# Split-precision query, key and value projections in the last attention of a four-layer kernel

## The chip, the cores and the metric

The kernel runs on one core of one Trainium2 chip. The metric is the device time of one execution in microseconds (us): the median of the runs shown. One further execution was recorded by the profiler; its own time stands in the table below, beside its span from the first to the last instruction.

## What is computed

The program is four layers of "modulated layer norm, then attention, then feed-forward" on 16 batches of 256 tokens by 256 features. Only the last attention is touched. Its reference, cut to what matters:

```python
qkv = x @ w_qkv                              # x: [tokens, 256], w_qkv: [256, 768]
q, k, v = jnp.split(qkv, 3, axis=-1)
q, k = elu(q) + 1, elu(k) + 1                # per head; 16 heads of 16
running_kv   = decay_scan(k * v, decay)      # s_t = decay * s_(t-1) + x_t, over the tokens
running_ksum = decay_scan(k, decay)
den = clip(sum(q * running_ksum, over the head), 1e-6)
out = (q * running_kv / den) @ w_out
```

`x` is the modulated layer norm of the residual stream, and `out`, multiplied by a gate, is added to that stream. Inputs and outputs are 32-bit floats.

## The kernel before

The program has eight stages, an attention and a feed-forward for each of four layers. Each stage walks over the 16 batches in "slots". In slot `i` each engine does a fixed, hand-written list of steps on batch `i` and on its neighbours: steps that prepare run on `i + 1` or `i + 2` (the helper `ahead`), steps that finish run on `i - 1` or `i - 2`. Each engine executes its list strictly in the order of the code, and semaphores (one per named step, `s.q`, `s.h` and so on) tie the engines together. The helper `slots` writes out the first and last slots and puts the middle ones into a hardware loop of two slots per turn.

The layer norm takes five steps: `ln_stats` (VectorE, L476 to L481), `ln_rstd` (GpSimd, L488 and L490), `ln_apply` (VectorE, L497), `ln_transpose` (TensorE, L507) and `modulate` (ScalarE, L517, which writes `hT[b.par]`, the input of the stage, from PSUM). `gated` (VectorE, L533) multiplies a stage's output by its gate, and `add_to_x` (GpSimd, L538) adds it to the residual `X`.

In the last attention the lists of slot `i` are:

- TensorE (`l3a_tensor`): after `h(i)`, the query and key projections of batch `i` (`project`, L1175: two output halves times two input halves, a stationary 128 by 128 weight tile against 256 columns of `hT`); the denominators of `i - 1` (L1187); the value projection of `i` (L1175); the transpose for `i + 1` (L507); the output product of `i - 2` (L1207); the transpose of the widened reciprocals of `i - 1` (`wide_T`, L1197).
- ScalarE (`l3a_scalar`): Relu and Exp of the query product and of the key product (L1237, L1238), the copy of the value product (`l3_v`, L1255), `widen(i - 1)` (L1244), `modulate(i + 1)`.
- VectorE (`l3a_vector`): statistics of `i + 2`, `ln_apply(i + 1)`, the features of `q` and `k` (L1270), the scan of `k` (L1290), the reciprocal of the denominators of `i - 1` (L1278, L1280), `gated(i - 2)` after the output product of `i - 2`, the scan of `k * v` (L1301), the division of `i - 1` (L1309).
- GpSimd (`l3a_pool`): `ln_rstd(i + 2)`, `kv` (L1331), `qs` (L1336), `num` after the second scan (L1340), `add_to_x(i - 2)`.
- SyncE loads each batch's gate, and in slot 1 of a stage the weights of the stage after it (L2490).

A 32-bit product of 128 by 128 by 256 appears as two matmul records in the trace. The first feed-forward (`l0f_tensor`) and the second one already multiply with high and low parts: the helper `matmul3` issues three products (high by high, high by low, low by high) in the 32-bit format with a rounded mantissa that the code calls `F32R`, and each of them is one record (L1020). `plain_pool` is the GpSimd list of the third layer's two stages; in slot `i` it does `ln_rstd(i + 2)` and `add_to_x(i - 1)`.

Of the kernel before, what the change touches and what calls it, by code (L numbers as in the profile page):

```python
# [212 lines left out]
def build(nc, ins, y_out, first=0, last=8):  # L213
    ctx = ExitStack()
    with ctx:
# [5 lines left out]
        def sb(name, shape, dt=F32, stack=ctx):  # L221
# [20 lines left out]
                        "num": 1, "qs": 1, "den_ps": 1, "clip": 1, "rden": 1, "wide": 1, "wide_ps": 1, "o": 1,  # L242
                        "y_ps": 1},
            "L3_ffn": {"p_ps": 1, "htok_ps": 1, "hsq": 1, "sq": 1, "mx": 1, "ht": 1, "n_ps": 1, "zr": 3, "z": 1, "zT_ps": 1,
# [14 lines left out]
        def ga_loaded(pl, b):  # L259
# [45 lines left out]
                                                    "we_hi", "we_lo", "lut_step", "f_ps", "f_step", "f_set", "a_zero", "a_wo", "a_dot", "a_exp", "a_lam",  # L305
                                                    "a_pad", "a_one")}

# [138 lines left out]
        l3_den = sb("l3_den", [P, TT, HEADS], F32, work)  # L446
        l3_wide = sb("l3_wide", [P, TT, D], F32, work)
        work.close()

# [202 lines left out]
        def bank(i, rows=P):  # L652
            return PS[0:rows, i, :]
# [512 lines left out]
        def l3a_tensor(pe, pl, s):  # L1166
            psum_free(pe, pl)
            pe.wait_ge(w_in[6], 16 * len(weights[6]))

            def project(b, n, done, free):  # L1170
                if (b - 1).ok:
                    pe.wait_ge(*free(b - 1))
                for m in range(KH):
                    for kh in range(KH):
                        last_ = pe.matmul(bank(1 + n)[:, m * T:(m + 1) * T],  # L1175
                                          l3_wqkv[:, kh, n * D + m * P:n * D + (m + 1) * P],
                                          hT[b.par][:, kh, :], start=kh == 0, stop=kh == 1)
                last_.then_inc(done.sem, 1)
# [32 lines left out]
            def slot(i):  # L1211
                if i.ok:
                    pe.wait_ge(*s.h(i))
                    project(i, 0, s.q_ps, s.q)
                    project(i, 1, s.k_ps, s.k)
                if (i - 1).ok:
                    denominators(i - 1)
                if i.ok:
                    project(i, 2, s.hfree, s.v)
                ahead(ln_transpose, pe, pl, i, 1)  # L1220
                if (i - 2).ok:
                    out(i - 2)
                if (i - 1).ok:
                    wide_T(i - 1)
# [3 lines left out]
        def l3a_scalar(act, pl, s):  # L1228
# [11 lines left out]
            def widen(b):  # L1240
                act.wait_ge(*s.rden(b))
                if (b - 1).ok:
# [3 lines left out]
                               ACT.Copy).then_inc(s.wide.sem, 1)  # L1246

            def slot(i):
                if i.ok:
                    elu_parts(i, 0, s.q_ps, s.eq)  # L1250
                    elu_parts(i, 1, s.k_ps, s.ek)
                    act.wait_ge(*s.hfree(i))
                    if (i - 1).ok:
                        act.wait_ge(*s.kv(i - 1))
                    act.activation(l3_v[:, :], bank(3), ACT.Copy).then_inc(s.v.sem, 1)  # L1255
                if (i - 1).ok:
                    widen(i - 1)
                ahead(modulate, act, pl, i, 1)

# [60 lines left out]
        def l3a_pool(pool, pl, s):  # L1320
            memory_free(pool, pl)

            def slot(i):
                ahead(ln_rstd, pool, pl, i, 2)
                if i.ok:
# [12 lines left out]
                    if (b - 2).ok:  # L1338
                        pool.wait_ge(*s.y_ps(b - 2))
                    pool.tensor_tensor(l3_num[b.par][:, :, :], l3_qk[0][:, :, :], l3_skv[:, :, :], ALU.mult).then_inc(s.num.sem, 1)  # L1340
                if (i - 2).ok:
                    add_to_x(pool, pl, s, i - 2)
# [1079 lines left out]
        def plain_pool(pool, pl, s):  # L2422
# [3 lines left out]
            def slot(i):  # L2426
                ahead(ln_rstd, pool, pl, i, 2)
                if (i - 1).ok:
                    add_to_x(pool, pl, s, i - 1)

            slots(pool, slot, -2, (4, 14), B)
# [127 lines left out]
```

## Time and profile before

| | |
|---|---|
| median of 3 runs | 2160.86 us (2156.38 to 2165.47) |
| the profiled execution | 2160.2 us, of which the span is 2158.4 us |
| busy, whole span | TensorE 1859.6 us (86%), VectorE 1373.9 us (64%), GpSimd 895.4 us (41%), ScalarE 747.4 us (35%) |
| granted TensorE clock | 0.934 of full speed on average |
| query, key and value products of the last attention (L1175) | 384 records, from 1814.6 to 1961.4 us |

Times of rows are microseconds from the start of the span. "Busy" of TensorE is modelled from pipelined matmuls, whose records overlap: the time from the start of one group to the start of the next says what a group takes from the engine's sequence. The span and the execution's own time differ by 1.8 us, which lie around the first and last instruction.

### The profile page before, as it was taken

To read this page: it belongs to the slowest core of one execution; us is meant where nothing else is said; L and a number is where in the kernel's file an instruction comes from. 1 tells how busy PE (TensorE), PEld (TensorE's weight loads), DVE (VectorE), ACT (ScalarE), POOL (GpSimd) and SP (SyncE) were. 2 spreads that over 40 slices of the span, in tenths; PEclk is the share of its full clock that TensorE was granted. 3 is DMA by queue.
4 is the path that set the end of the run, shared out by engine and by line. 5 is a ranking of instruction groups with operands and counts; after the bars stand their busy time and mean duration, and the time that the engine had idled before them with its cause. 6 is when DMAs were issued, how large, how long until landed. Compare 5 with 4: busy or idle time off the path is not lost.

```text
span 2158.4 us, 40010 instructions
## 1 busy us (share of the span) xinstructions
PE 1859.6 (86%) x13400; PEld 1273.0 (59%) x13400; DVE 1373.9 (64%) x3587; ACT 747.4 (35%) x1511; POOL 895.4 (41%) x965
## 2 busy tenths in 40 slices
PE   8999999689995888888888885899876788998887
PEld 5555555689983454544444434667665566886443
DVE  4767777365543555555555544888864776887776
ACT  2444444112222545545455450111122222443332
POOL 0354545565552435444344332322334223663333
PEclk7999999799997999999999997999999888999887
DMA  6100000100006553444544500000001100000111
GB/s 234 40 9 5 7 6 7 31 11 8 9 8 121 126 98 66 98 85 78 92 77 82 104 8 11 8 10 7 10 28 31 28 15 18 13 15 13 36 32 44
DMA packets 68177, 93.34 MB, mean 43 GB/s; under 512 B 9852, under 2 KB 62316, under 8 KB 64748
## 3 DMA queue, kind: packets, MB, share of 16 engines
q1 hardware_dynamic: 68076, 92.01, 18.9%
q8 instruction: 61, 1.00, 0.2%
q14 instruction: 40, 0.33, 0.0%
HBM read 61.70 MB, written 29.49 MB: 42 GB/s over the span
## 4 chain that ended last, share of the span: by engine, by line
PE 66%; DVE 18%; issue 7%; POOL 3%; ACT 3%; DMA 1%; DVEq 1%; SPq 0%; POOLq 0%; ACTq 0%
PE PS L1020 16%; PE PS L668 3%; PE PS L725 3%; PE PS L1965 3%; PE PS L1841 3%; PE PS L1175 2%; PE PS L741 2%; PE PS L507 2%; DVE xn L497 2%; PE PS L2004 2%; PE PS L1896 2%; PE PS L1893 2%; PE PS L722 2%; DVE negmax L2180 2%; PE PS L1938 2%
## 5 line engine op out<-in xcount | busy, mean ns | idle before, releaser
L2180 DVE TENSOR_REDUCE negmax<-PS 128x2 f32<-128x512 f32 (+1 forms) x384 | 247.2, 685 | 272.1 <-PE PS L1896 153.7
L538 POOL TENSOR_TENSOR X<-X,y_sb 128x512 f32 (+1 forms) x128 | 165.2, 1290 | 185.6 <-DVE y_sb L533 180.6
L533 DVE TENSOR_TENSOR y_sb<-PS,ga_sb 128x512 f32<-128x512 f32 x96 | 66.4, 691 | 195.3 <-PE PS L769 50.1
L2100 ACT ACTIVATE pw<-PS 128x512 f32<-128x512 f32 x256 | 139.1, 599 | 120.9 <-PE PS L1941 120.5
L1020 PE MATMUL PS<-we_hi,h_parts 128*128 128x512 f32 x512 | 179.9, 412 | 0.0
L497 DVE TENSOR_SCALAR xn<-X,mv,rs 128x256 f32 (+1 forms) x256 | 155.3, 648 | 22.5 <-POOL rs L490 21.2
L517 ACT ACTIVATE hT<-PS,modT 128x256 f32<-128x256 f32 x256 | 129.9, 558 | 106.0 <-PE PS L507 104.2
L1020 PE MATMUL PS<-l_h_parts,lut_hi 128*128 128x256 f32 (+1 forms) x768 | 145.4, 291 | 6.7 <-POOL l_h_parts L1143 6.7
L488 POOL TENSOR_TENSOR rs<-mv,eps 128x2 f32<-128x2 f32 x128 | 26.7, 208 | 294.5 <-DVE mv L481 294.3
L1509 DVE SCALAR_TENSOR_TENSOR l_acc<-PS,rt_g,l_acc 128x256 f32<-128x256 f32 x256 | 106.1, 475 | 30.8 <-PE PS L1020 25.8
L1020 PEld LDWEIGHTS PS<-l_h_parts,lut_hi 128*128 128x128 f32 (+1 forms) x768 | 117.8, 184 | 9.6 <-issue 5.4
L1020 PEld LDWEIGHTS PS<-we_hi,h_parts 128*128 128x128 f32 x512 | 99.1, 194 | 26.6 <-issue 5.9
L1020 PE MATMUL PS<-l_h_parts,lut_lo 128*128 128x256 f32 (+1 forms) x384 | 110.3, 287 | 0.0
L507 PE MATMUL PS<-ident,xn 128*128 128x128 f32 x512 | 81.1, 282 | 31.3 <-DVE xn L497 30.6
L1020 PE MATMUL PS<-we_lo,h_parts 128*128 128x512 f32 x256 | 103.0, 402 | 0.0
L1175 PE MATMUL PS<-hT,l_wqkv 128*128 128x256 f32 x384 | 94.3, 397 | 4.9 <-ACT hT L517 4.0
L490 POOL TENSOR_TENSOR rs<-rs,half 128x2 f32<-128x2 f32 x128 | 93.9, 734 | 10.0
L1089 ACT ACTIVATE l0f_act<-PS 128x256 f32<-128x256 f32 x96 | 36.8, 383 | 175.1 <-PE PS L1020 175.1
L476 DVE BATCH_NORM_STATS2 st<-X 128x6 f32 (+1 forms) x256 | 95.1, 413 | 1.9 <-DMA X<-in_x 1.6
L1152 POOL TENSOR_TENSOR l0f_hid_parts<-l0f_hid,l0f_hid_parts 128x256 fp32r<-128x256 f32 x96 | 72.2, 753 | 50.5 <-DVE l0f_hid_parts L1014 50.0
L507 PEld LDWEIGHTS PS<-ident,xn 128*128 128x128 f32 x512 | 59.3, 143 | 54.8 <-DVE xn L497 37.6
L988 POOL TENSOR_TENSOR l_ms<-l_ms,half 128x32 f32<-128x32 f32 x16 | 87.1, 5442 | 1.3
(270 smaller groups left out, 4392.4 us busy)
## 6 DMA issues: line engine op xcount, KB each, us to landing
ga_sb<-ga_dram SPq DMA_DIRECT2D x128, 128.0 KB, 2.9
qk_dram<-qk_parts SPq DMA_DIRECT2D x64, 192.0 KB, 2.8
KS<-qk_dram SPq DMA_DIRECT2D x32, 384.0 KB, 6.0
QS<-qk_dram SPq DMA_DIRECT2D x32, 384.0 KB, 9.4
qk_dram<-qk_parts SPq DMA_DIRECT2D x64, 128.0 KB, 2.8
wmod<-in_wmod SPq DMA_DIRECT2D x4, 1536.0 KB, 14.9
qk_dram<-qk_parts SPq DMA_DIRECT2D x64, 64.0 KB, 2.5
y_out<-X SPq DMA_DIRECT2D x16, 256.0 KB, 2.2
```

What stands on the lines that cost most here:

```text
L476: last_ = dve.bn_stats(st6[b.par][:, t, :], xb(b)[:, t, :])
L490: pool.tensor_tensor(rs[b.par][:, :], rs[b.par][:, :], half[:, 0:TT], ALU.pow).then_inc(s.rstd.sem, 1)
L497: last_ = dve.tensor_scalar(xn[b.par][:, t, :], xb(b)[:, t, :], mv[b.par][:, t, 0:1], rs[b.par][:, t:t + 1], ALU.subtract, ALU.mult)
L507: last_ = pe.transpose(PS[:, 0, kh * T + t * P:kh * T + (t + 1) * P], xn[b.par][:, t, kh * P:(kh + 1) * P], ident[:, :])
L517: last_ = act.activation(hT[b.par][:, kh, :], PS[:, 0, kh * T:(kh + 1) * T], ACT.Identity, bias=modT[:, sub, 0, kh, bass.ds(b.n, 1)], scal ...
L538: pool.tensor_tensor(xb(b), xb(b), y_sb[b.par][:, :, :], ALU.add).then_inc(s.x.sem, 1)
L988: pool.tensor_tensor(ms_sb[:, :], ms_sb[:, :], half[:, 0:TT * HEADS], ALU.pow).then_inc(s.rn.sem, 1)
L1020: last_ = pe.matmul(out, x.bitcast(F32R), y.bitcast(F32R), start=start and n == 0, stop=stop and n == 2)
L1175: last_ = pe.matmul(bank(1 + n)[:, m * T:(m + 1) * T], l3_wqkv[:, kh, n * D + m * P:n * D + (m + 1) * P], hT[b.par][:, kh, :], start=kh == ...
L1509: dve.scalar_tensor_tensor(l1_acc[b.par][:, t, :], bank(1 + (2 * q + t) % 4)[:, e * D:(e + 1) * D], rt_g[b.par][:, t, x_:x_ + 1], l1_acc[b ...
L2100: act.activation(to.rearrange("p a n -> p (a n)"), bank(4 + (2 * n + pr) % 3), ACT.Exp).then_inc(s.prob.sem, 1)
L2180: dve.tensor_reduce(to, src, AX.X, ALU.max, negate=True).then_inc(s.max.sem, 1)
```

## The change

The stage's three projections use `matmul3` on high and low parts of the weights and of `hT`.

- The weights are split once, by two GpSimd instructions on 128 by 1536 elements, placed in `plain_pool` in slot 2 of the third layer's feed-forward, behind a wait on the weights' DMA.
- The high part of `hT` of batch `i + 1` is a ScalarE copy (`high_bits`), in slot `i` behind `modulate(i + 1)` and ahead of the copy of the value product.
- `modulate(i + 1)` moves with it, from the end of ScalarE's slot to that place; on TensorE the transpose for `i + 1` moves from behind the value projection to a place ahead of the denominators.
- The low part of batch `i + 1` is a GpSimd subtraction in slot `i`, behind `num(i)` and ahead of `add_to_x(i - 2)`.
- TensorE's slot waits for `h_lo(i)` in place of `h(i)`.

```diff
         def l3a_tensor(pe, pl, s):
             psum_free(pe, pl)
             pe.wait_ge(w_in[6], 16 * len(weights[6]))
+            pe.wait_ge(setup["wqkv"], 2)
...
-                        last_ = pe.matmul(bank(1 + n)[:, m * T:(m + 1) * T],
-                                          l3_wqkv[:, kh, n * D + m * P:n * D + (m + 1) * P],
-                                          hT[b.par][:, kh, :], start=kh == 0, stop=kh == 1)
+                        last_ = matmul3(pe, bank(1 + n)[:, m * T:(m + 1) * T],
+                                        [w[:, kh, n * D + m * P:n * D + (m + 1) * P] for w in (l3_whi, l3_wlo)],
+                                        [l3_h_parts[b.par][:, c, kh, :] for c in range(2)], kh == 0, kh == 1)
...
             def slot(i):
                 if i.ok:
-                    pe.wait_ge(*s.h(i))
+                    pe.wait_ge(*s.h_lo(i))
                     project(i, 0, s.q_ps, s.q)
                     project(i, 1, s.k_ps, s.k)
+                ahead(ln_transpose, pe, pl, i, 1)
                 if (i - 1).ok:
                     denominators(i - 1)
                 if i.ok:
                     project(i, 2, s.hfree, s.v)
-                ahead(ln_transpose, pe, pl, i, 1)
...
+            def high_bits(b):
+                act.wait_ge(*s.h(b))
+                if (b - 2).ok:
+                    act.wait_ge(*s.hfree(b - 2))
+                act.activation(l3_h_parts[b.par][:, 0].bitcast(F32R), hT[b.par][:, :, :], ACT.Copy).then_inc(s.h_hi.sem, 1)
+
             def slot(i):
                 if i.ok:
                     elu_parts(i, 0, s.q_ps, s.eq)
                     elu_parts(i, 1, s.k_ps, s.ek)
+                ahead(modulate, act, pl, i, 1)
+                if (i + 1).ok:
+                    high_bits(i + 1)
+                if i.ok:
                     act.wait_ge(*s.hfree(i))
...
                 if (i - 1).ok:
                     widen(i - 1)
-                ahead(modulate, act, pl, i, 1)
...
                     pool.tensor_tensor(l3_num[b.par][:, :, :], l3_qk[0][:, :, :], l3_skv[:, :, :], ALU.mult).then_inc(s.num.sem, 1)
+                if (i + 1).ok:
+                    b = i + 1
+                    pool.wait_ge(*s.h_hi(b))
+                    pool.tensor_tensor(l3_h_parts[b.par][:, 1].bitcast(F32R), hT[b.par][:, :, :], l3_h_parts[b.par][:, 0], ALU.subtract)\
+                        .then_inc(s.h_lo.sem, 1)
                 if (i - 2).ok:
                     add_to_x(pool, pl, s, i - 2)
...
+                if PHASES[first + pl] == "L2_ffn" and pl + 1 < len(sigs) and i.reg is None and i.off == 2:
+                    pool.wait_ge(w_in[6], 16 * len(weights[6]))
+                    pool.tensor_tensor(l3_whi[:, :, :].bitcast(F32R), l3_wqkv[:, :, :],
+                                       zero[:, :].unsqueeze(1).broadcast_to([P, KH, 3 * D]), ALU.add).then_inc(setup["wqkv"], 1)
+                    pool.wait_ge(setup["wqkv"], 1)
+                    pool.tensor_tensor(l3_wlo[:, :, :].bitcast(F32R), l3_wqkv[:, :, :], l3_whi[:, :, :], ALU.subtract)\
+                        .then_inc(setup["wqkv"], 1)
```

## Rows read from the trace of the kernel before

**Rows 1.** Windows: us, each engine's busy us (count), granted clock, DMA share, GB/s.

```profile
1900.00:1920.00 20.00, 19.34 (x103) 16.54 (x102) 17.57 (x38) 8.62 (x16) 12.29 (x13) 1.00 0.06 16
```

**Rows 2.** Timeline, TensorE's slot: start, us, engine, line, operation, out<-in, count [idle before <-releaser].

```profile
1880.78 3.72 PE L1175 MATMUL PS<-hT,l_wqkv 128*128 128x256 f32 x16 [0.18 <-ACT hT L517]
...
1885.14 1.97 PE L1175 MATMUL PS<-hT,l_wqkv 128*128 128x256 f32 x8
...
1886.95 0.60 PE L507 MATMUL PS<-ident,xn 128*128 128x128 f32 x4
...
1887.38 1.89 PE L1207 MATMUL PS<-l_wo,l_num 128*128 128x256 f32 x8
...
1890.19 1.13 PE L1175 MATMUL PS<-hT,l_wqkv 128*128 128x256 f32 x4 [0.33 <-ACT hT L517]
```

**Rows 3.** Timeline, the same slot on the other engines.

```profile
1885.02 0.59 ACT L1238 ACTIVATE l_e<-PS 128x512 f32<-128x512 f32 x1
...
1887.23 0.60 ACT L1255 ACTIVATE l_v<-PS 128x512 f32<-128x512 f32 x1 [1.61 <-PE PS L1175]
...
1889.06 1.00 ACT L517 ACTIVATE hT<-PS,modT 128x256 f32<-128x256 f32 x2
1889.18 1.27 POOL L1336 TENSOR_TENSOR l_qs<-l_qk,l_sk 128x512 f32<-128x512 f32 x1
...
1889.40 0.69 DVE L533 TENSOR_TENSOR y_sb<-PS,ga_sb 128x512 f32<-128x512 f32 x1 [0.92 <-PE PS L1207]
1890.01 1.57 DVE L1301 TENSOR_TENSOR_SCAN l_skv<-l_dec,l_kv 128x256 f32<-128x256 f32 x2
...
1891.74 1.27 POOL L1340 TENSOR_TENSOR l_num<-l_qk,l_skv 128x512 f32<-128x512 f32 x1 [1.29 <-DVE l_skv L1301]
```

**Rows 4.** Timeline, three-term products of the first feed-forward: two of its threes.

```profile
523.06 0.50 PE L1020 MATMUL PS<-l_h_parts,lut_hi 128*128 128x256 f32 x2
...
527.02 0.40 PE L1020 MATMUL PS<-l_h_parts,lut_hi 128*128 128x256 f32 x2
```

**Rows 5.** Groups by line and shape, GpSimd, whole span: busy us, mean ns | idle before.

```profile
L1152 POOL TENSOR_TENSOR l0f_hid_parts<-l0f_hid,l0f_hid_parts 128x256 fp32r<-128x256 f32 x80 | 60.6, 758 | 46.4 <-DVE l0f_hid_parts L1014 45.9
```

**Rows 6.** Timeline, a GpSimd instruction and the two scans that start beside it.

```profile
1832.42 1.27 POOL L1336 TENSOR_TENSOR l_qs<-l_qk,l_sk 128x512 f32<-128x512 f32 x1
...
1832.50 2.32 DVE L1301 TENSOR_TENSOR_SCAN l_skv<-l_dec,l_kv 128x256 f32<-128x256 f32 x2 [0.62 <-POOL l_kv L1331]
```

**Rows 7.** Timeline and one window, third layer's feed-forward: TensorE after idle times.

```profile
1790.50 1.13 PE L1575 MATMUL PS<-l_lb,l_ax 128*128 128x256 f32 x4 [0.43 <-DVE l_ax L1616]
...
1798.68 2.08 PE L1575 MATMUL PS<-l_lb,l_ax 128*128 128x256 f32 x4 [2.22 <-DVE l_ax L1616]
1800.55 1.77 PE L1580 MATMUL PS<-hT,l_la 128*128 128x256 f32 x4
...
1799.00:1800.00 1.00, 1.00 (x3) 0.82 (x3) 0.52 (x4) 0.00 (x0) 0.28 (x2) 0.50 0.00 0
```

**Rows 8.** Timeline, that stage's slots 1 and 2; L1365's durations in ns, min/median/max.

```profile
1670.75 0.33 SPq L2490 DMA_DIRECT2D l_wqkv<-in_l_wqkv  x1
...
1693.01 1.26 POOL L538 TENSOR_TENSOR X<-X,y_sb 128x512 f32<-128x512 f32 x1
1693.05 1.69 DVE L497 TENSOR_SCALAR xn<-X,mv,rs 128x256 f32<-128x256 f32 x2
...
L1365 DVE TENSOR_TENSOR rt_eq<-rt_l,rt_m x80: 174/175/1085, 1328.9 to 2146.3; 128x16 f32<-128x16 f32 x80
```

**Rows 9.** Timeline and chain of waits: the last attention's first and last batch.

```profile
1814.57 7.67 PE L1175 MATMUL PS<-hT,l_wqkv 128*128 128x256 f32 x24 [0.78 <-DVE y_sb L533]
1814.59 1.27 POOL L538 TENSOR_TENSOR X<-X,y_sb 128x512 f32<-128x512 f32 x1 [3.72 <-DVE y_sb L533]
...
1827.16 1.27 POOL L1340 TENSOR_TENSOR l_num<-l_qk,l_skv 128x512 f32<-128x512 f32 x1 [1.21 <-DVE l_skv L1301]
...
1955.42 3.72 PE PS L1175 x16
```

More of the change, by code:

```diff
@@ L242, in build @@
                         "num": 1, "qs": 1, "den_ps": 1, "clip": 1, "rden": 1, "wide": 1, "wide_ps": 1, "o": 1,
-                        "y_ps": 1},
+                        "y_ps": 1, "h_hi": 1, "h_lo": 1},
             "L3_ffn": {"p_ps": 1, "htok_ps": 1, "hsq": 1, "sq": 1, "mx": 1, "ht": 1, "n_ps": 1, "zr": 3, "z": 1, "zT_ps": 1,
@@ L305, in build @@
                                                     "we_hi", "we_lo", "lut_step", "f_ps", "f_step", "f_set", "a_zero", "a_wo", "a_dot", "a_exp", "a_lam",
-                                                    "a_pad", "a_one")}
+                                                    "wqkv", "a_one")}
         wbuf = lambda n, shape, k=2, dt=F32: [sb(f"{n}{i}", shape, dt, work) for i in range(k)]
@@ L447, in build @@
         l3_wide = sb("l3_wide", [P, TT, D], F32, work)
+        l3_whi, l3_wlo = sb("l3_whi", [P, KH, 3 * D], F32, work), sb("l3_wlo", [P, KH, 3 * D], F32, work)
+        l3_h_parts = wbuf("l3_h_parts", [P, 2, KH, T])
         work.close()
```

## The prediction

> **What bounds the kernel now.** I read the windows of the stage first, then one slot of its timeline, engine by engine, and last the waits into and out of the stage. In the windows [rows 1] TensorE is busy for 19.34 of 20 us at the full clock, VectorE for 17.57, GpSimd for 12.29, ScalarE for 8.62: TensorE sets the pace, and VectorE follows closely. In the timeline [rows 2] the slot that starts at 1880.78 lasts 9.41 us, to 1890.19, and TensorE waits 0.18 and 0.33 us for `modulate` at its two ends; all the rest is its own queue. The other engines of that slot [rows 3] show something that does not matter now and will: `num` of batch `i`, the last product that GpSimd makes in its slot, starts at 1891.74 and ends at 1893.01, 12.23 us after TensorE began that batch and 2.8 us after TensorE began the next one. Today only the division one slot later needs it.
>
> **Part 1, the products.** Eight records of L1175 take 1886.95 - 1885.14 = 1.81 us, 0.226 each [rows 2]; 24 per slot make 5.43 us. In the first feed-forward eleven threes of the same shape lie between 523.06 and 527.02 [rows 4]: 3.96 us for 33 products, 0.120 each; 36 make 4.32 us. TensorE is relieved of 1.11 us per slot, 17.8 us over 16 slots, if it stays the bound. The Trainium skill (TensorE: Matmul & The Clock Gate, section Back-to-back issue gap) gives columns over 2.4 GHz plus 2.5 ns, 109 ns for 256 columns, as an estimate; by it the sum below would be 0.4 us shorter per slot, some 5.5 us in all, about 2236. The row has the weight loads of this very helper in it, so the row decides.
>
> **Part 2, the new order: a ring.** TensorE's batch `i + 1` now waits for its low part. That subtraction stands on GpSimd behind `num(i)`; `num(i)` needs the scan of `k * v` of batch `i`; that scan stands on VectorE behind `gated(i - 2)`, which needs the output product that TensorE issues in slot `i`; and the scan's input needs the value product of slot `i`. So a slot's head waits for nearly everything of the slot before. I walk the ring from TensorE's start of batch `i`, at the full clock:
> - The query and key products end at 24 x 0.120 = 2.88.
> - Relu and Exp of the key: in the trace Exp ends at 1885.61, 1.21 after the sixteenth record is issued (1880.78 + 16 x 0.226 = 1884.40) [rows 2, 3]. Here: 4.09.
> - `modulate(i + 1)` takes 1.00 [rows 3]; its transposes (0.43, 1887.38 - 1886.95 [rows 2]) now follow the key product and are over in time. To 5.09. The high copy has no row; the nearest is the copy of the value product, same size, 0.60 [rows 3]: 5.69. (From nothing to 0.6: as it stands just ahead of the next step's input, the ring changes by at most 0.1.)
> - The value product: 2.88 + 0.43 + denominators + 1.44. The denominators are 1885.14 - 1880.78 - 3.62 = 0.74 [rows 2]. It is issued by 5.49; its copy starts 0.28 later (1887.23 - 1886.95 [rows 2, 3]), at 5.77, and ends at 6.37.
> - `kv` and then `qs` on GpSimd: `qs` starts 1.35 after the copy's end (1889.18 - 1887.83 [rows 3]), at 7.72, and ends at 8.99.
> - The scans end 1.13 after `qs` ends, both when they start with it (1834.82 against 1833.69 [rows 6]) and when they start late in it (1891.58 against 1890.45 [rows 3]): 10.12. The way over the output product is shorter: issued from 5.49, `gated` 2.02 later, the scans 0.61 after that, 1.57 long [rows 2, 3]: 9.69.
> - `num` starts 0.16 later and takes 1.27 [rows 3]: 11.55. The low part, one more subtraction of that size, 1.27: 12.82. TensorE starts 0.13 after its input is ready (1890.19 - 1890.06 [rows 2, 3]): 12.95.
>
> So the slot is 12.95 us where it was 9.41: what is taken from TensorE is gone, and 3.5 us are added. TensorE's own list ends near 7.9 (5.49, output product 8 x 0.226, widened transposes about 0.6), so it idles for some 5 us in every slot.
>
> **Part 3, the clock.** After 0.43 us of idle, four products of the third layer's feed-forward took 1.13 us; after 2.22 us the granted clock was 0.50, the 1.2 GHz level, and four took 2.08, the next four 1.77 [rows 7]. From 1798.68 to 1802.32 that is 3.64 us for what eight records take in 1.81 plus an end of about 0.2: 1.6 us lost. Here the idle time is 5 us, beyond the longer of the two, so I expect a low clock at the head of every slot, where the query and key products open the ring. The loss lies between nothing (the low stretch passes in the idle time) and 2.9 (all 24 products at twice their time); I take 1.2, near the row but under it, since a longer idle time can swallow part of the low stretch. The slot becomes 14.15.
>
> **Part 4, into and out of the stage.** The first batch waits for its own low part, which stands behind the `add_to_x` that starts at 1814.59 [rows 9]: 1814.59 + 1.27 + 1.27 + 0.13 = 1817.26, 2.7 later than 1814.57. Its slot ran at the low clock (24 records in 7.67 us [rows 9]) and `num` ended 13.86 us after its start; a three-term product at the low clock has no row, between 0.12 and 0.24 it can be 3.4 us better or 0.9 worse for 36; I take it as equal. With the low part, slot 0 lasts 15.3, and batch 1 starts at 1832.5. Fourteen slots of 14.15 follow: batch 15 starts at 2030.6, where it was 1955.42 [rows 9]: +75.2. From there on the chain is the old one, with `num` at 11.55 + 1.2 in place of 12.23: +0.5.
>
> **Part 5, splitting the weights.** GpSimd's cost per element is (1270 - 758) / 256 = 2.0 ns [rows 3, 5], so 1536 elements take 1.27 + 1024 x 2.0 ns = 3.3 us, twice 6.6 us. The weights were issued at 1670.75, 23 us before GpSimd gets there (1694.27, after `add_to_x` of that slot) [rows 8], so the wait itself costs nothing; were they late, `ln_rstd(5)` and `add_to_x(2)` would wait behind, and VectorE's `ln_apply(5)` with them. What costs is that VectorE's small two-operand steps fall into these 6.6 us. The scans above waited until the GpSimd instruction beside them was over [rows 6], and a routing step of 175 ns once took 1085 [rows 8]. The routing of a batch is a serial chain of such steps, so I take 6 us, between 0.9 (one hold of the size seen) and 6.6. The Trainium skill (SBUF — State Buffer, section Who interferes with whom) says that VectorE with two SBUF inputs and a reading GpSimd instruction lock each other out for whole instructions; by that rule it is the full 6.6, by the one hold seen in the routing 0.9, and the total would be 2242 or 2237.
>
> **Sum.** 75.2 + 0.5 + 6 = 81.7 us on the profiled execution's 2160.2: 2241.9. The median of the runs shown is 0.7 above that execution, so I give 2242.
>
> **Rivals.**
> - The ring at the full clock. The low stretch would have to pass inside the idle time; rows 7 speak against it, since there it lay on the work. 14 x 1.2 = 16.8 less: 2225.
> - The ring with a deep clock loss, all query and key products at 1.2 GHz: 14 x 1.7 = 24 more: 2266. For it: TensorE idles longer than anywhere in rows 7.
> - Faster: TensorE stays the bound. One mechanism decides: whether the low part of `i + 1` is done when TensorE ends slot `i`, at 9.41 - 1.11 = 8.3. VectorE would just allow it (17.57 of 20 us [rows 1] is 8.3 per slot of 9.41). Then 16 x 1.1 = 17.6 less, 2.7 and 6 more: 2151. Against it: in the walk `num` alone ends at 11.55, and in the trace of before at 12.23.
> - The change doesn't do what it says: three-term products on parts made by ScalarE and GpSimd take as long as before (0.151 each). All 36 lie on the ring: 1.1 more per slot, 15 in all: 2257. Against it: rows 4 are the same helper and shape.
>
> **How the numbers follow.** Forecast (ring, part of each head at the low clock) 0.72; ring at the full clock 0.12; ring with deep loss 0.08; products no cheaper 0.04; TensorE stays the bound 0.02; something between that and no change 0.02. The forecast's own range comes from the clock (0.5 to 2 us per slot: -10 to +11) and the weights (-5 to +1). With the full-clock case in, less part 5 at its lower end, the low end is 2219; the high end, 2260, takes in the costlier products and half of the deep loss. Faster or slower means by over 0.5%, about what a measurement of this kernel can tell from no change: faster 0.02, same 0.02, slower 0.96.
>
> **What would show it.** In the timeline of the changed kernel: slots of the last attention of 13 to 15 us; TensorE's head of each slot released by GpSimd's subtraction, after an idle time near 5 us; that subtraction right behind `num`; L1020 in place of L1175 there, 36 records per batch; a granted clock clearly under 1.0 in those windows, with the low stretch in the head; VectorE held in slot 3 of the third layer's feed-forward. The prediction is wrong if the subtraction is over before TensorE ends its slot, or if `num` of a batch ends less than 10 us after TensorE began it.

## The result, and the profile of the changed kernel

The changed kernel takes 2250.27 us (median of 4 runs, 2248.49 to 2254.99) where the kernel before, on the same chip, takes 2163.16: a ratio of 1.0412, 95% interval 1.0385 to 1.0439. It is slower by 4.1%; the prediction was 2242, with a range of 2219 to 2260. The profiled execution took 2254.99 us, the longest of the four; its span is 2253.2 us, the mean granted clock 0.914. Its span is 94.8 us longer than that of before, and all of it arises between the split of the weights and the end of the last attention: ahead of the split the changed kernel is 0.6 us early (a `gated` starts at 1691.66, before at 1692.24), and from the last `gated` of the stage to the end both take 186 us.

Line numbers have moved: the three-term product is L1022, the transposes L509, denominators L1190, output product L1210, widened transposes L1200, `modulate` L519, the high copy L1255, the value copy L1268, `kv` L1343, `qs` L1348, `num` L1352, the low part L1356, `gated` L535, the scan of `k * v` L1313.

The windows of the changed kernel (us; busy us and count of each engine; granted clock, DMA share, GB/s), the first the same stretch as [rows 1]:

```profile
1900.00:1920.00 20.00, 15.15 (x99) 14.51 (x98) 11.96 (x21) 8.65 (x16) 7.17 (x7) 0.82 0.04 8
...
1850.00:1900.00 50.00, 33.02 (x192) 31.24 (x193) 32.00 (x59) 14.72 (x27) 24.95 (x25) 0.77 0.03 9
1900.00:1950.00 50.00, 35.20 (x214) 33.43 (x213) 30.78 (x54) 18.25 (x34) 21.52 (x21) 0.79 0.03 9
1950.00:2000.00 50.00, 33.52 (x198) 31.25 (x197) 31.98 (x58) 16.36 (x30) 24.02 (x23) 0.80 0.04 8
```

Against [rows 1], TensorE is now busy for two thirds of the time (66 to 70% of the long windows), at a mean clock near 0.8, and no other engine is near its limit: VectorE 62 to 64%, GpSimd 43 to 50%. No engine is full and the stage is longer, so something is waited for. The timeline of one slot shows that the engines wait for each other, in a circle; it answers [rows 2] and [rows 3]. First TensorE:

```profile
1911.66 0.79 PE L1022 MATMUL PS<-l_h_parts,l_whi 128*128 128x256 f32 x2 [4.85 <-POOL l_h_parts L1356]
...
1916.94 0.86 PE L509 MATMUL PS<-ident,xn 128*128 128x128 f32 x4
...
1918.46 0.49 PE L1022 MATMUL PS<-l_h_parts,l_whi 128*128 128x256 f32 x2
...
1919.98 1.89 PE L1210 MATMUL PS<-l_wo,l_num 128*128 128x256 f32 x8
...
1921.70 0.60 PE L1200 MATMUL PS<-ident,l_wide 128*128 128x128 f32 x4
...
1927.23 0.80 PE L1022 MATMUL PS<-l_h_parts,l_whi 128*128 128x256 f32 x2 [4.92 <-POOL l_h_parts L1356]
```

and the other engines of that slot, in order of time:

```profile
1917.67 0.59 ACT L1241 ACTIVATE l_e<-PS 128x512 f32<-128x512 f32 x1
1918.15 1.02 ACT L519 ACTIVATE hT<-PS,modT 128x256 f32<-128x256 f32 x2
...
1919.21 0.63 ACT L1255 ACTIVATE l_h_parts<-hT 128x512 fp32r<-128x512 f32 x1
...
1920.18 0.60 ACT L1268 ACTIVATE l_v<-PS 128x512 f32<-128x512 f32 x1 [0.34 <-PE PS L1022]
...
1922.13 1.26 POOL L1348 TENSOR_TENSOR l_qs<-l_qk,l_sk 128x512 f32<-128x512 f32 x1
1922.70 1.82 DVE L1313 TENSOR_TENSOR_SCAN l_skv<-l_dec,l_kv 128x256 f32<-128x256 f32 x2
...
1924.69 1.27 POOL L1352 TENSOR_TENSOR l_num<-l_qk,l_skv 128x512 f32<-128x512 f32 x1 [1.29 <-DVE l_skv L1313]
...
1925.91 1.26 POOL L1356 TENSOR_TENSOR l_h_parts<-hT,l_h_parts 128x512 fp32r<-128x512 f32 x1
```

The slot lasts 15.57 us, from the row at 1911.66 to the one at 1927.23. TensorE has emptied its own list at 1922.31 and then sits idle for 4.92 us until the low part is done; the low part follows `num` directly; `num` waits for the scans. The high copy was ready at 1919.84, six us before GpSimd came to use it.

How the slots stand in the whole stage: the first batch, the second and the last, then the last `gated` of the stage.

```profile
1822.56 0.77 PE L1022 MATMUL PS<-l_h_parts,l_whi 128*128 128x256 f32 x2 [3.43 <-POOL l_h_parts L1356]
1837.62 0.79 PE L1022 MATMUL PS<-l_h_parts,l_whi 128*128 128x256 f32 x2 [7.32 <-POOL l_h_parts L1356]
...
2048.21 0.80 PE L1022 MATMUL PS<-l_h_parts,l_whi 128*128 128x256 f32 x2 [4.77 <-POOL l_h_parts L1356]
...
2067.11 0.69 DVE L535 TENSOR_TENSOR y_sb<-PS,ga_sb 128x512 f32<-128x512 f32 x1 [2.09 <-PE PS L1210]
```

From 1837.62 to 2048.21 there are 14 slots, 15.04 us each on average. The heads in between are released by L1356 as well.

And the split of the weights, in the third layer's feed-forward, which answers [rows 8]:

```profile
1692.48 4.12 DVE L499 TENSOR_SCALAR xn<-X,mv,rs 128x256 f32<-128x256 f32 x2
...
1693.65 2.79 POOL L2449 TENSOR_TENSOR l_whi<-l_wqkv,zero 128x1536 fp32r<-128x1536 f32 x1
1696.52 3.52 POOL L2452 TENSOR_TENSOR l_wlo<-l_wqkv,l_whi 128x1536 fp32r<-128x1536 f32 x1
...
1696.92 3.16 DVE L1382 TENSOR_TENSOR rt_eq<-rt_l,rt_m 128x16 f32<-128x16 f32 x1
...
1704.01 2.07 PE L1592 MATMUL PS<-l_lb,l_ax 128*128 128x256 f32 x4 [6.71 <-DVE l_ax L1633]
```

`ln_apply` takes 4.12 us where it took 1.69 [rows 8], and a routing step of 0.17 us takes 3.16: each ends with the GpSimd instruction beside it. TensorE waits 6.71 us at the end of that chain, where it waited 2.15 before.

### The profile page after: what moved, and what is told of

Same layout as the page of the kernel before. It is cut to its first block, busy times and chain, and to the rows that moved or that the text cites. A ratio compares the mean times of both kernels' runs of the same rounds, so it can differ in the third digit from the quotient of the medians.

```text
span 2253.2 us, 40451 instructions
## 1 busy us (share of the span) xinstructions
PE 1874.9 (83%) x13592; PEld 1301.3 (58%) x13592; DVE 1403.1 (62%) x3587; ACT 757.3 (34%) x1527; POOL 919.9 (41%) x983
## 4 chain that ended last, share of the span: by engine, by line
PE 64%; DVE 16%; issue 9%; POOL 5%; ACT 2%; DMA 2%; DVEq 1%; SPq 1%; POOLq 0%; ACTq 0%
PE PS L1022 19%; PE PS L670 3%; PE PS L1858 3%; PE PS L727 2%; PE PS L1982 2%; PE PS L743 2%; PE PS L509 2%; PE PS L2021 2%; PE PS L724 2%; DVE xn L499 2%; PE PS L1913 2%; PE PS L1910 2%; PE PS L1962 1%; PE PS L1955 1%; DVE negmax L2197 1%
## 5 line engine op out<-in xcount | busy, mean ns | idle before, releaser
L535 DVE TENSOR_TENSOR y_sb<-PS,ga_sb 128x512 f32<-128x512 f32 x96 | 66.4, 691 | 196.3 <-PE PS L771 50.2
L499 DVE TENSOR_SCALAR xn<-X,mv,rs 128x256 f32 (+1 forms) x256 | 173.0, 717 | 22.3 <-POOL rs L492 21.3
L1022 PE MATMUL PS<-we_hi,h_parts 128*128 128x512 f32 x512 | 179.9, 412 | 0.0
L1022 PE MATMUL PS<-l_h_parts,l_whi 128*128 128x256 f32 x384 | 103.1, 368 | 79.2 <-POOL l_h_parts L1356 79.2
L519 ACT ACTIVATE hT<-PS,modT 128x256 f32<-128x256 f32 x256 | 130.2, 560 | 106.4 <-PE PS L509 104.9
L1022 PE MATMUL PS<-l_h_parts,lut_hi 128*128 128x256 f32 (+1 forms) x768 | 145.4, 291 | 6.7 <-POOL l_h_parts L1145 6.7
L1022 PEld LDWEIGHTS PS<-l_h_parts,l_whi 128*128 128x128 f32 x384 | 84.9, 271 | 83.4 <-POOL l_h_parts L1356 58.5
L1022 PEld LDWEIGHTS PS<-l_h_parts,lut_hi 128*128 128x128 f32 (+1 forms) x768 | 117.8, 184 | 9.6 <-issue 5.4
L1022 PEld LDWEIGHTS PS<-we_hi,h_parts 128*128 128x128 f32 x512 | 99.2, 194 | 26.5 <-issue 5.9
L509 PE MATMUL PS<-ident,xn 128*128 128x128 f32 x512 | 83.8, 288 | 32.0 <-DVE xn L499 31.3
L1022 PE MATMUL PS<-l_h_parts,lut_lo 128*128 128x256 f32 (+1 forms) x384 | 110.2, 287 | 0.0
L1022 PE MATMUL PS<-we_lo,h_parts 128*128 128x512 f32 x256 | 103.0, 402 | 0.0
L509 PEld LDWEIGHTS PS<-ident,xn 128*128 128x128 f32 x512 | 61.0, 147 | 54.0 <-DVE xn L499 38.8
```

The source lines that it names most:

```text
L499: last_ = dve.tensor_scalar(xn[b.par][:, t, :], xb(b)[:, t, :], mv[b.par][:, t, 0:1], rs[b.par][:, t:t + 1], ALU.subtract, ALU.mult)
L509: last_ = pe.transpose(PS[:, 0, kh * T + t * P:kh * T + (t + 1) * P], xn[b.par][:, t, kh * P:(kh + 1) * P], ident[:, :])
L519: last_ = act.activation(hT[b.par][:, kh, :], PS[:, 0, kh * T:(kh + 1) * T], ACT.Identity, bias=modT[:, sub, 0, kh, bass.ds(b.n, 1)], scal ...
L1022: last_ = pe.matmul(out, x.bitcast(F32R), y.bitcast(F32R), start=start and n == 0, stop=stop and n == 2)
```

## The experiments

The runs stand beside runs of the kernel before on the same chip.

| run | what differs | median us | median of before, us | ratio to before, 95% |
|---|---|---|---|---|
| e1 | after, low part early | 2219.43 | 2162.14 | 1.0273 (1.0235 to 1.0311) |
| e2 | after, old 32-bit products | 2274.64 | 2162.14 | 1.0515 (1.0472 to 1.0557) |
| e3 | after, TensorE's idle time filled | 2234.20 | 2162.14 | 1.0329 (1.0291 to 1.0368) |
| e4 | before, weights split | 2167.86 | 2162.14 | 1.0029 (1.0011 to 1.0047) |
| e5 | after, order put back, low part ahead of `num` | 2206.07 | 2157.92 | 1.0219 (1.0170 to 1.0268) |
| e6 | before, moved order alone | 2192.24 | 2157.92 | 1.0151 (1.0107 to 1.0195) |
| e7 | after, every ring opened | 2187.27 | 2157.92 | 1.0116 (1.0067 to 1.0164) |
| e8 | after, order put back, low part behind `num` | 2250.20 | 2160.05 | 1.0414 (1.0384 to 1.0445) |
| e9 | e7, denominators ahead of a scan | 2186.23 | 2160.05 | 1.0112 (1.0083 to 1.0141) |

The theory is the ring of the prediction: TensorE's next batch waits for a low part that stands behind `num`. The rivals: the products are dear, the added work itself is dear, or the clock makes most of it.

### e1: the low part at the head of GpSimd's slot

```diff
 def slot(i):                       # GpSimd
     ahead(ln_rstd, pool, pl, i, 2)
+    if (i + 1).ok: low part of i + 1
     if i.ok: kv, qs, num of i
-    if (i + 1).ok: low part of i + 1
     if (i - 2).ok: add_to_x(pool, pl, s, i - 2)
```

> The changed kernel with one edit: GpSimd makes the low part of batch i+1 at the head of its slot, ahead of kv(i), not behind num(i). Theory (the ring through num sets the slot): the low part can be done 1.3 us after the high copy, some 7 us after TensorE began batch i, so TensorE's head waits for it no longer than its own list lasts; the slot falls from 15.0 us to 9 to 10.5 us (now set by VectorE and GpSimd), the clock in the stage returns to about 1.0, and the total is 2160 to 2190 us. Rival (the three-term products or the reordered transposes cost the time): nothing of that changes, the slot stays above 14 us and the total within 10 us of 2250.

The time fell by 31 us against the changed kernel, to 2219.43, and no head in steady state waits for the low part any more. But the slots are still 12.3 us on average (10.7 to 13.3, from `modulate` to `modulate` between 1847.89 and 1995.36), which I did not expect. The waits between 1850 and 2000 us (total us, times, longest) say why, and a row of the timeline under them shows one such wait:

```profile
DVE y_sb L535 <- PE PS L1210: 49.3, 13, 5.3
...
PE PS L509 <- DVE xn L499: 26.1, 12, 2.7
```

```profile
1908.28 1.10 PE L509 MATMUL PS<-ident,xn 128*128 128x128 f32 x4 [2.10 <-DVE xn L499]
```

A second ring lies under the first. The change put TensorE's transposes ahead of the denominators and the value product. They wait for `ln_apply`, which VectorE issues at the start of its slot, behind the division and the scans of the slot before; those stand behind `gated`, which needs the output product, which TensorE issues behind the transposes. So the low part was a cause, and it was not the only thing that the change had put into a circle.

### e2: the wait without the new products

```diff
-last_ = matmul3(pe, bank(1 + n)[...], [w[...] for w in (l3_whi, l3_wlo)],
-                [l3_h_parts[b.par][:, c, kh, :] for c in range(2)], kh == 0, kh == 1)
+last_ = pe.matmul(bank(1 + n)[...], l3_wqkv[...], hT[b.par][:, kh, :], start=kh == 0, stop=kh == 1)
```

The parts are made and waited for, and not used.

> The changed kernel with the three projections back as 32-bit products of hT and the weights as loaded; everything else stays, TensorE still waits for the low part (which nothing then reads). Theory (ring): the two products ahead of the key's Exp take 16 x 0.226 = 3.62 us in place of 2.88 at the full clock, so the slot grows by about 0.7 us over the changed kernel's 15.0, to 15.2 to 16.2, total 2252 to 2268 us. Rival (the three-term products cost the time): without them the total falls back to 2165 to 2185 us.

It took 2274.64 us, 7 more than the upper end of what was expected of the ring and 90 more than that of the rival. Two heads of its timeline, 15.45 us apart; the 14 slots of the stage are between 15.2 and 17.1 us, 16.3 on average:

```profile
1932.89 5.13 PE L1178 MATMUL PS<-hT,l_wqkv 128*128 128x256 f32 x16 [4.93 <-POOL l_h_parts L1356]
1948.34 5.93 PE L1178 MATMUL PS<-hT,l_wqkv 128*128 128x256 f32 x16 [5.09 <-POOL l_h_parts L1356]
```

The wait alone, with the old products, makes the whole loss and more. The three-term products give back 24.4 us (2274.64 less 2250.27; 25.4 by the differences to before); the prediction had put 15 on them inside the ring, at full-clock prices. Part of each head runs at the low clock, which may be the rest; that was not tried. That the products are dear is out.

### e3: TensorE's idle time filled

```diff
     if (i - 1).ok:
         wide_T(i - 1)
+    if i.ok:
+        for n in range(33):
+            pe.matmul(bank(7)[:, 0:T], l3_whi[...], l3_wlo[...], start=True, stop=True)
```

The 33 products write a bank that nobody reads.

> The changed kernel with 33 more products of 128 x 128 by 256 into an unused PSUM bank at the end of each slot of TensorE in the last attention, about 4 us at the full clock, inside its idle time of about 5 us; nothing reads them. Theory (the 5 us of idle time bring the low clock to the head of the next slot, at about 2 us per slot): the granted clock of the stage rises from 0.8 to about 1.0, the 24 products of the head take 2.9 us in place of 4.3 to 5.3, the slot is 13.0 to 13.3 us, the total 2220 to 2230 us. Rival (the low clock in the head has another cause, or the head's length is not on the ring): slot 14.5 us or more, total 2245 us or more.

A window of e3, and under it three heads of its timeline:

```profile
1900.00:1950.00 50.00, 46.10 (x354) 43.52 (x354) 36.28 (x66) 19.76 (x36) 27.74 (x28) 1.00 0.03 9
```

```profile
1902.41 0.50 PE L1022 MATMUL PS<-l_h_parts,l_whi 128*128 128x256 f32 x2 [0.97 <-POOL l_h_parts L1360]
1915.45 0.51 PE L1022 MATMUL PS<-l_h_parts,l_whi 128*128 128x256 f32 x2 [0.89 <-POOL l_h_parts L1360]
1928.68 0.50 PE L1022 MATMUL PS<-l_h_parts,l_whi 128*128 128x256 f32 x2 [1.14 <-POOL l_h_parts L1360]
```

With useless work in place of idle time the clock is 1.00 and the slots are 13.04 and 13.23 us. That is the ring at the full clock, which the walk put at 12.95; over the stage the 14 slots are 13.17 us on average (from the second head at 1836.04 to the last at 2020.40; the first of them still begins at the low clock, and the other 13 are 13.08). The rest of the changed kernel's 15.04, 1.87 us per slot, is what the low clock costs in its profiled execution. By the medians the gain is 16 us, or 1.15 per slot: the profiled execution of the changed kernel took 4.7 us more than the median, and its four executions have mean clocks between 0.914 (2254.99 us) and 0.922 to 0.924 (2248.49 and 2249.77 us). The median of e3 lies 4 us above what was expected.

### e4: the split of the weights alone

```diff
+if PHASES[first + pl] == "L2_ffn" and pl + 1 < len(sigs) and i.reg is None and i.off == 2:
+    the two GpSimd instructions of the change, into l3_whi and l3_wlo
```

It is the kernel before with nothing else of the change; the split weights are not used.

> The kernel before with only the two GpSimd instructions added that split the weights in slot 2 of the third layer's feed-forward; nothing reads their results. Theory (GpSimd's two long instructions hold VectorE's two-operand steps): VectorE's layer norm step and one routing step last until the GpSimd instruction beside them ends, the next batch's gate comes 5 to 6 us later and nothing of it is won back: total 5 to 6 us over the kernel before, ratio 1.0023 to 1.0028. Rival (most of it is absorbed by VectorE's idle time in the following slots, or in the stage after): 0 to 2 us, ratio below 1.001.

The medians, over 12 and 17 runs, differ by 5.7 us; the interval of the ratio makes it 2 to 10. In the trace of the changed kernel the stage ends 5.35 us later than before (its last `add_to_x` starts at 1819.94, shown further below, against 1814.59 [rows 9]), though it came to the split 0.6 us early: from the `gated` ahead of the split to the next one it takes 14.46 us (1691.66 to 1706.12), before 8.63, and e4 14.48. So the split costs 5.8 us where it stands, and the 6 us of the prediction's part 5 hold.

### e5: the order put back, the low part ahead of `num`

```diff
 # TensorE: ahead(ln_transpose, pe, pl, i, 1) again behind project(i, 2, ...)
 # ScalarE: modulate and high_bits behind widen
 # GpSimd:
     kv, qs of i
+    if (i + 1).ok: low part of i + 1
     num of i
-    if (i + 1).ok: low part of i + 1
```

> The kernel after with its moved steps put back: TensorE's transposes again behind the value product, modulate and the high copy again at the end of ScalarE's slot, and the low part on GpSimd between qs and num. The three-term products and the split of the weights stay. If two rings of queue order make the loss (the low part behind num; the transposes, which wait for ln_apply at the end of VectorE's list, ahead of the denominators and the value product), neither is closed here: the high copy ends near 8.1 us of the slot, the low part near 9.8, the slot is 9.5 to 10.5 us, the granted clock near 1.0, and the time 2165 to 2185 us. If the loss comes from the added work itself (one more step on GpSimd and ScalarE, the lock between GpSimd and VectorE, the products), the slot stays at 13 us and the time over 2210.

It took 2206.07 us, some 9 to 13 us less than e1 (by the differences to before, and by the times) and 21 more than the upper end of what was expected. The slots are 11.8 us on average (10.4 to 13.1); this one is 12.07 us:

```profile
1901.80 0.51 PE L1022 MATMUL PS<-l_h_parts,l_whi 128*128 128x256 f32 x2 [2.25 <-POOL l_h_parts L1352]
...
1911.47 0.63 ACT L1255 ACTIVATE l_h_parts<-hT 128x512 fp32r<-128x512 f32 x1
1911.69 2.59 DVE L1313 TENSOR_TENSOR_SCAN l_skv<-l_dec,l_kv 128x256 f32<-128x256 f32 x2
1912.18 1.55 POOL L1352 TENSOR_TENSOR l_h_parts<-hT,l_h_parts 128x512 fp32r<-128x512 f32 x1
1913.87 0.79 PE L1022 MATMUL PS<-l_h_parts,l_whi 128*128 128x256 f32 x2 [2.48 <-POOL l_h_parts L1352]
```

The two rings are open, and a third, shorter one is left: value product, value copy, widening, `modulate`, high copy, low part, next head. I had put the end of the high copy at 8.1 us of the slot; it is at 10.30 (1912.10 less 1901.80), because part of the head runs at the low clock (the mean clock from 1900 to 1950 is 0.86, and the head takes 4.19 us, to 1905.99, in place of 2.88) and the widening waits for the denominators. In this slot `qs` ahead of the low part ends only 0.02 us after the high copy (1912.12), so GpSimd's own queue is nearly as late. TensorE still idles for 2.25 to 2.5 us in such a slot. The time lies between the two outcomes that I had set against each other; that the rest is this ring was read from the rows, and e7, which opens it, bears it out in part.

### e6: the moved order alone

```diff
 # kernel before; TensorE
+ahead(ln_transpose, pe, pl, i, 1)
 if (i - 1).ok: denominators(i - 1)
 if i.ok: project(i, 2, s.hfree, s.v)
-ahead(ln_transpose, pe, pl, i, 1)
 # ScalarE: modulate ahead of the value copy
```

> The kernel before with the two moves alone: TensorE's transposes of the next batch ahead of the denominators and the value product, modulate ahead of the value copy. No split, no new wait, 32-bit products. If the moved transposes close a ring of their own, a slot is: transposes 0.43, denominators 0.74, value and output product 3.6, gated 2.0 behind, scans, division, statistics and ln_apply some 5.5 more, so 12 to 13 us at the full clock and up to 15 with a low one: 2195 to 2235 us, TensorE waiting for ln_apply with the transposes. If the order is harmless without the wait for the low part, the slot stays at 9.4 and the time between 2155 and 2170.

The time is 2192.24 us, 34 more than before and 3 under the expected range: the slots are 11.3 us on average, where I had put 12 to 13. Three of TensorE's transposes in a row, 11.97 and 10.94 us apart:

```profile
1908.68 0.65 PE L507 MATMUL PS<-ident,xn 128*128 128x128 f32 x4 [2.04 <-DVE xn L497]
...
1920.65 0.66 PE L507 MATMUL PS<-ident,xn 128*128 128x128 f32 x4 [1.39 <-DVE xn L497]
...
1931.59 0.66 PE L507 MATMUL PS<-ident,xn 128*128 128x128 f32 x4 [2.04 <-DVE xn L497]
```

Two moves of existing steps, with nothing added, cost 1.5% of the whole kernel. TensorE waits for `ln_apply` with its transposes 13 times between 1850 and 2000 us, 23.8 us in all. The two moves were not run apart, but in this trace the value copy, which now stands behind `modulate`, is released by the value product each time and not by `modulate`: it is the moved transposes that close the second ring.

### e8: the order put back, the low part where the change has it

```diff
 # the kernel after; TensorE and ScalarE as in e5, GpSimd as in the change
```

> The kernel after with its moved steps alone put back (transposes behind the value product; modulate and the high copy at the end of ScalarE's slot); the low part stays behind num on GpSimd. If the walk holds, the low part behind num decides alone and the moved steps cost nothing while it does: the value copy even comes 0.4 us earlier, so the slot is 14.5 to 15.1 us and the time 2240 to 2252 us. If the moved steps make a part of the loss beside the low part, the time falls by more than 12 us, to 2210 to 2235, toward what the low part ahead of num gave (2206).

It took 2250.20 us, the same as the changed kernel. Two slots of 13.80 and 15.28 us (14.4 on average in this execution):

```profile
1893.41 0.80 PE L1022 MATMUL PS<-l_h_parts,l_whi 128*128 128x256 f32 x2 [4.35 <-POOL l_h_parts L1356]
1907.21 0.79 PE L1022 MATMUL PS<-l_h_parts,l_whi 128*128 128x256 f32 x2 [4.41 <-POOL l_h_parts L1356]
1922.49 0.80 PE L1022 MATMUL PS<-l_h_parts,l_whi 128*128 128x256 f32 x2 [4.50 <-POOL l_h_parts L1356]
```

So the moved order costs 34 us by itself (e6), about 10 us beside an early low part (e1 against e5, which also differ in where the low part stands), and nothing beside a late one. Rings don't add: the longest counts, and taking it away shows the next.

### e7 and e9: every ring opened

e7 has the transposes behind the value product, `modulate` and the high copy behind the value copy and ahead of the widening, the low part between `kv` and `qs`, and the weights split by ScalarE (high) and VectorE (low). e9 moves one more step:

```diff
 features(i, 0, s.q, s.eq)
 features(i, 1, s.k, s.ek)
+if (i - 1).ok: over_den(i - 1)
 scan of the keys of i
-if (i - 1).ok: over_den(i - 1)
```

> A version meant to keep the gain of the products: transposes behind the value product, modulate and the high copy behind the value copy and ahead of the widening, the low part on GpSimd between kv and qs; the weights split by ScalarE (high) and VectorE (low) in place of GpSimd. If TensorE's queue is the bound once both rings are open, its slot is 8.3 us plus what the low part is late, 8.8 to 9.6 in all, and with 1.7 us for the weights the time is 2148 to 2168 us. If VectorE (some 8.3 us of work per slot) or the later qs and num set the pace, the slot is 10 us or more and the time 2172 to 2190.

> The version with both rings open and the weights split by ScalarE and VectorE, with one step of VectorE's list moved: the maximum and the reciprocal of the denominators go ahead of the scan of the keys. In that version TensorE waited 21.5 us in 150 for the widened denominators, which stood on VectorE behind that scan. If that wait is what is left of the loss, some 1 us per slot goes: 2168 to 2178 us. If VectorE's whole list, with the time that GpSimd holds it, sets the pace (45.5 us busy of 50), only the kind of wait changes and the time stays at 2180 to 2190.

e7 took 2187.27 us and e9 2186.23, each as its second case had it: both are far better than the change (2250), and still 1.1 to 1.2% slower than before. In their profiled executions the slots last 10.4 and 10.3 us on average from `modulate` to `modulate` (before 9.4), which is some 15 of the 26 to 29 us; the first batch, which still waits for its own low part behind the last `add_to_x`, adds 2.65 us, and the split of the weights about 3. The rest was not placed. In the waits of e7 (total us, times, longest; 1850 to 2000 us) TensorE's largest is this:

```profile
PE PS L1200 <- ACT l_wide L1247: 21.5, 13, 2.3
```

Two neighbours in e7's timeline, the scan of the keys and `kv`:

```profile
1902.08 2.30 DVE L1302 TENSOR_TENSOR_SCAN l_sk<-l_dec,l_qk 128x256 f32<-128x256 f32 x2
1902.12 1.71 POOL L1343 TENSOR_TENSOR l_kv<-l_qk,l_v 128x512 f32<-128x512 f32 x1 [0.72 <-DVE l_qk L1282]
```

A window of e7 (busy us of TensorE, its weight loads, VectorE, ScalarE, GpSimd; clock):

```profile
1900.00:1950.00 50.00, 40.69 (x288) 37.17 (x287) 48.04 (x82) 23.84 (x43) 39.86 (x35) 0.97 0.05 13
```

The same window of e9:

```profile
1900.00:1950.00 50.00, 40.52 (x286) 35.56 (x285) 49.48 (x84) 23.99 (x44) 36.23 (x35) 1.00 0.06 13
```

And TensorE's wait for the same tile in e9:

```profile
PE PS L1200 <- ACT l_wide L1247: 8.8, 13, 0.8
```

In e9 TensorE's wait for the widened denominators shrank from 21.5 to 8.8 us, as meant, and the time did not move. VectorE is busy for 48.04 of these 50 us in e7 and for 49.48 in e9: there it has become the bound (in the 50 us before it was 45.60 and 46.73). It has no new work in this stage; its steps have become longer. Per slot it is busy for about 10 us in both, where the same steps took 8.2 before (43.70 of 50 us from 1900, in slots of 9.37). The scan of the keys takes 2.30 us beside `kv` on GpSimd, where it takes 1.27 alone (1920.20 in e5's timeline, 1.27), and GpSimd's `kv` takes 1.71 in place of 1.27. One more GpSimd instruction per slot, and its neighbours pushed beside VectorE's scans, is paid for on VectorE: that much of the rival "the added work itself is dear" stands, with these 26 to 29 us of the 87 as its upper bound. It is read from the rows; a version with the low part on another engine was not run. A version that beats the kernel before was not found. One that takes work off VectorE as well (`ln_apply` on ScalarE, for instance) was not tried.

## Why the prediction was right, and where it was off

**What bounds after, and by what (parts 1 and 2): right.** The walk can be laid beside the slot at 1911.66, whose 24 query and key products took 5.28 us (to 1916.94) where the walk at the full clock has 2.88 (e3: 2.99, from 1915.45 to 1918.44); 2.40 is taken off each time. Key Exp ends at 4.20 (predicted 4.09), `modulate` 5.11 (5.09), high copy 5.78 (5.69), value copy 6.72 (6.37), `qs` starts at 8.07 (7.72), the scans end at 10.46 (10.12), `num` ends at 11.90 (11.55), the low part at 13.11 (12.82), the next head at 13.17 (12.95). The one step that is off is the value copy, 0.35 late: it follows the value product, which was issued 0.43 later than walked. Of these, 0.27 are the transposes, which still began at the low clock (0.70 us, from 1916.94 to the denominators, for 0.43), and 0.08 each the denominators and the value product itself, at the full clock. e3 puts the ring at the full clock at 13.04 and 13.23.

**The clock (part 3): the mechanism was right; the size fits the medians and was too small for the profiled execution.** I took 1.2 us per slot, between 0 and 2.9. By the medians of e3 and of the changed kernel it is 1.15. In the profiled execution, by which the sum was made, it is 1.87 per slot over the stage: in the slot at 1911.66 the head alone lost 2.40, in the one at 1897.33 (head 4.32 us long) 1.44. There, 0.7 more per slot over 14 slots is 9 us, the better part of what the sum missed. The granted clock around two heads (windows of the changed kernel, as above; the clock is the third number from the end):

```profile
1911.66:1916.94 5.28, 5.28 (x24) 5.28 (x25) 2.00 (x3) 1.08 (x2) 2.06 (x3) 0.50 0.01 3
1917.64:1918.46 0.82, 0.82 (x11) 0.82 (x9) 0.16 (x1) 0.82 (x3) 0.00 (x0) 1.00 0.00 0
...
1922.30:1924.30 2.00, 0.00 (x1) 0.00 (x0) 2.00 (x3) 0.00 (x0) 1.10 (x1) 1.00 0.05 17
1924.30:1927.20 2.90, 0.00 (x0) 0.00 (x0) 2.86 (x8) 0.00 (x0) 2.51 (x3) 0.50 0.11 34
```

My reason for going under the row was that a longer idle time can swallow part of the low stretch. It does: ahead of the head at 1927.23 the clock has been at 0.50 for 2.9 us of the wait. What I had wrong is that the low stretch would then be over sooner. It still covered the first 3.3 us of that head (0.50 from 1927.20 to 1930.50), and all 5.28 us of the one at 1911.66, where the stretch that I went by [rows 7] was at the low level for 3.3 us (0.50 from 1798.68 to 1802.00 in the trace of before). The Trainium skill (TensorE: Matmul & The Clock Gate, section HAM oscillation — how this bites in real kernels) tells of a kernel in which a wait that recurs in every tile makes every tile start at the low clock. The trace agrees: the first row of each of the 16 heads lasts 0.77 to 0.80 us, where in e3, with the wait filled, it lasts 0.50 or 0.51 from the third head on.

**Into and out of the stage (part 4).** The first batch's low part stands behind the last `add_to_x` of the stage before, as predicted:

```profile
1819.94 1.26 POOL L540 TENSOR_TENSOR X<-X,y_sb 128x512 f32<-128x512 f32 x1 [3.29 <-DVE y_sb L535]
1821.15 1.26 POOL L1356 TENSOR_TENSOR l_h_parts<-hT,l_h_parts 128x512 fp32r<-128x512 f32 x1
```

The head follows the start of that `add_to_x` by 2.62 us (1822.56 less 1819.94), where it came 0.02 before it [rows 9]: 2.64 more, predicted 2.7. Slot 0 lasted 15.06 us, predicted 15.3. The way from the last batch's head to the last `gated` is 18.90 us, 2.13 more than before; I had given 0.5. 1.70 of it lie ahead of the next `gated` (2058.45 less 2048.21 is 10.24, before 8.54): in the last head the low clock again cost more than the 1.2 that I had set against the saving of the products (the clock is 0.50 there from 2048.21 to 2053.50).

**The weights (part 5): the size was right, the path in part.** 5.8 us in the trace where the split stands, 5.7 by e4, for 6. I had put it on VectorE's small two-operand steps. One of them pays 3.0 us of it (3.16 for 0.17); another 2.4 fall on `ln_apply` (4.12 for 1.69), which I did not name.

**The sum.** By the trace, 5.35 + 2.64 + 84.80 + 2.13 = 94.9 us, where 84.80 is the way from the first head to the last (225.65 against 140.85 before). The prediction had 81.7, with 72.5 (75.2 less 2.7) in the place of the 84.80: there lie 12.3 of the 13.2 us. The clock is 9 of these; 0.2 us per slot, 3 us in all, is the ring itself (13.17 for 12.95). The median of the runs, 2250.27, is nearer to 2242 than the profiled execution. That the forecast came within 8 us of it is in part luck: the clock term was a choice between bounds 40 us apart (0 to 2.9 us in 14 slots).

**The rivals.** The full-clock ring did not come about, though e3 shows what it would give; the deep clock loss came in some slots (the head at 1911.66) and not in others (1897.33); "the products are no cheaper" is out by e2. In "TensorE stays the bound" one sentence was wrong: that a single mechanism decides it, the low part's end. e1 opened that wait, and 57 us of loss to the kernel before were left. And in part 2, "its transposes now follow the key product and are over in time" was true only because the ring of the low part is longer (e8); by itself the move makes TensorE wait for `ln_apply` (e6). I had looked at when the moved step's input is ready in the long slot, and not asked whether that input itself stands behind what the step now precedes.

## What to carry to other kernels

When an operand of the engine that sets the pace gets a new producer, walk from that producer back along the queue it stands in until you come to the same engine: if the way closes within one iteration, its length is the new period wherever it is longer than the list of the busiest engine, however little each engine is then busy. Do the same for every step that is moved ahead of something, one at a time, because a shorter ring stays hidden behind a longer one and appears only when that is opened. And price a wait that recurs in every iteration with the clock it leaves behind: here a wait of 5 us in 15 cost 1 to 2 us more.

## What the runs showed of the hardware that was not expected

- The low clock begins in the wait and lasts into the work that follows it. A three of products of 128 by 128 by 256 takes 0.64 us at the low level (1912.46 to 1913.10 in the changed kernel, clock 0.50) and 0.36 at the full one (1918.90 to 1919.26, the same slot).
- Useless products in place of idle time made the kernel 16 us faster (e3), with nothing else changed: the granted clock went from 0.79 to 1.00.
- The hold between VectorE and GpSimd reached a step that reads one tile: `ln_apply` went from 1.69 to 4.12 us beside the split. The Trainium skill (SBUF — State Buffer, section Who interferes with whom) names this form, a `tensor_scalar`, among those that can take the shared ports; the row agrees.
